# Landmark columns copied at register offsets instead of gathered by a product; loads, weights and TensorE's order rearranged

### What is the reference?

```python
# token mixing: x is (n, c, l, h) = (32, 64, 256, 4)
q, k, v = proj(Wq_w, Wq_b), proj(Wk_w, Wk_b), proj(Wv_w, Wv_b)
ew = jnp.exp(w_bias * local_mask)
ek = jnp.exp(k)
num = jnp.einsum('ts,nsd->ntd', ew, ek * v)
den = jnp.einsum('ts,nsd->ntd', ew, ek)
y = jax.nn.sigmoid(q) * num / den
h = y @ out_w + out_b + _flatten(x)
h = layernorm(h) * ln_g + ln_b
h = jnp.concatenate([h, txt], axis=1)
# landmark attention on query = layernorm(h); 16 heads of 16
Q, K, V = (heads(query @ W.T + b) for W, b in ((Wq, bq), (Wk, bk), (Wv, bv)))
landmarks = K[:, :, landmark_idx, :]
C_Q, C_K = _sq_dists(Q, landmarks), _sq_dists(K, landmarks)
W_sq = C_K[:, :, landmark_idx, :]
Phi_Q, Phi_K = jnp.exp(-C_Q / temperature), jnp.exp(-C_K / temperature)
W_kernel = jnp.exp(-W_sq / temperature) + REG * jnp.eye(NUM_LANDMARKS)
Z = jnp.einsum('bhnk,bhnd->bhkd', Phi_K, V)
Y = jnp.linalg.solve(W_kernel, Z)
out_unnorm = jnp.einsum('bhnk,bhkd->bhnd', Phi_Q, Y)
```

### What does the change do?

For at most 16 landmarks the gathering products after the transposes go. The landmark rows are read into registers of VectorE, which copies 16 columns of the split x, one instruction each, at register offsets. The copies of `t` out of PSUM move from VectorE to ScalarE, the low half of x moves to another place in VectorE's list. The input half of `h` becomes a job ahead of `z`, and the rest of `h` goes behind `v`. At the start the first x is loaded during setup, loads change queues, the value bias is loaded later, and the later part's weights are loaded and split one and two turns later.

```diff
@@ landmark_tables
         def _(sy):
-            for dst, src in loads:
-                sy.dma_start(dst, src).then_inc(loaded, 16)
             for dst, src in token_loads:
                 sy.dma_start(dst, src).then_inc(token_weights, 16)
+            for half in (slice(0, C), slice(C, P)):
+                sy.dma_start(a["x"][half, 0, :, :].rearrange("p l h -> p (l h)"),
+                             ins["x"][0:1].rearrange("n c l -> c (n l)")).then_inc(t.semaphore("a_x_loaded0"), 16)
 
         @block.scalar
         def _(act):
+            for dst, src in loads:
+                act.dma_start(dst, src).then_inc(loaded, 16)
             for dst, src in weights_loads:
                 act.dma_start(dst, src).then_inc(weights, 16)
-            act.wait_ge(weights, 16 * len(weights_loads))
-            for n in "qkv":
-                act.activation(a["attn_w" + n][:, 0, :, :], a["attn_wf" + n][:, :, :], ACT.Copy).then_inc(wa_high, 1)
...
+            act.wait_ge(weights, 16 * len(weights_loads))
+            for n in "qkv":
+                act.activation(a["attn_w" + n][:, 0, :, :], a["attn_wf" + n][:, :, :], ACT.Copy).then_inc(wa_high, 1)
...
@@ systems_phase
-                 + [("ak", 0, 4), ("ak", 1, 4), ("aq", 0, 4), ("aq", 1, 4), ("h", 0, 2)]
-                 + [("v", i, 4) for i in range(NT)] + [("ck", i, 4) for i in range(CH)])
+                 + [("ak", 0, 4), ("ak", 1, 4), ("aq", 0, 4), ("aq", 1, 4)]
+                 + [("v", i, 4) for i in range(NT)] + [("h", 0, 2)] + [("ck", i, 4) for i in range(CH)])
...
+        H_AHEAD = ("z", 0) if slots == SMALL else ("h", 0)
...
-                    for c in range(NT):
+                        mm = pe.transpose(o[:, c * P:(c + 1) * P], XN[:, x.par, c, i * P:(i + 1) * P], t.ident[:, :])
+                    for c in range(NT if slots != SMALL else 0):
                         mm = pe.matmul(o[:, T:T + P], XN[:, x.par, c, i * P:(i + 1) * P], t.gather[:, c, :],
...
-                    pe.wait_ge(free["xt"].sem, free["xt"].upto(x))
+                    if stage == "ak" and slots == SMALL:
+                        pe.wait_ge(xl_made.sem, xl_made.upto(x))
+                    else:
+                        pe.wait_ge(free["xt"].sem, free["xt"].upto(x))
...
+            stages = [(skew, step_of[stage](i)) for stage, i, skew in order]
+            stages.insert(next(n for n, job in enumerate(order) if job[:2] == H_AHEAD), (2, h_input))
+            pipeline(pe, stages, peel=8)
...
-                pipeline(act, [(2, exp_k), (2, exp_q), (5, kernels_k), (4, norm2), (3, norm1), (4, take_xt),
-                               (5, kernels_q), (4, take("ak")), (4, take("aq")), (0, split_x), (4, take_v), (0, high_weights)],
+                pipeline(act, [(2, exp_k), (2, exp_q), (5, kernels_k), (4, norm2), (3, norm1), (5, take_turned(act)), (4, take_xt),
+                               (5, kernels_q), (4, take("ak")), (4, take("aq")), (0, split_x), (4, take_v), (2, high_weights)],
...
+            def landmark_columns(x):
+                ve.wait_ge(free["xt"].sem, free["xt"].upto(x))
+                for k, row in enumerate(landmark_rows):
+                    ve.tensor_copy(XT[:, :, :, T + k:T + k + 1], XT[:, :, :, bass.ds(row, 1)]).then_inc(xl_made.sem, 1)
...
-                near = near[2:] + near[:2]
+                near = near[2:] + near[1:2]
...
-            pipeline(ve, head + dev[11:] + [(2, denominator)] + [(5, clamp("cq", i)) for i in range(CH)] + [
-                (5, take_turned), (4, low_xt), (2, inverse(0)), (2, inverse(1)), (2, y)] + near + [
+            pipeline(ve, head + dev[11:] + known[:2] + [(2, denominator)] + gap + known[2:3] + [(5, clamp("cq", i)) for i in range(CH)] + [
+                *turned, (4, low_xt), *columns, (2, inverse(0)), (2, inverse(1)), (2, y)] + near + [
```

More of the change, by code:

```diff
@@ L163, in landmark_tables @@
         spread = sb("spread", [NL, hpc, slots])
-        hot = sb("hot", [NL, T])
+        hot = sb("hot", [NL, T]) if slots != SMALL else None
         both = sb("both", [NL, 2])
@@ L183, in landmark_tables @@
         weights_loads += [(a[name][:, :], ins[name].broadcast_to([P, M])) for name in ("ln_g", "ln_b")]
-        weights_loads += [(a["bvz"][h % hpc * slots:(h % hpc + 1) * slots, h // hpc, 0:DA],
-                           ins["bv"][:, h * DA:(h + 1) * DA].broadcast_to([slots, DA])) for h in range(HA)]
         weights = t.semaphore("a_weights")
@@ L252, in _ @@
             ve.memset(a["bvz"][:, :, DA:R], 0.0)
-            link(ve.memset(t.gather[:, :, :], 0.0))
+            if slots != SMALL:
+                link(ve.memset(t.gather[:, :, :], 0.0))
             ve.wait_ge(loaded, 16 * len(loads))
@@ L262, in _ @@
             link(ve.tensor_copy(spread[:, :, :], pick[:, 0:slots].unsqueeze(1).broadcast_to([NL, hpc, slots])))
-            link(ve.tensor_scalar(hot[:, :], iota[:, :], token[:, 0:1], None, ALU.is_equal))
+            if slots != SMALL:
+                link(ve.tensor_scalar(hot[:, :], iota[:, :], token[:, 0:1], None, ALU.is_equal))
             link(ve.tensor_copy(both[:, 0:1], count[:, 1:2]))
@@ L267, in _ @@
             ve.wait_ge(product, 1)
-            for c in range(NT):
-                link(ve.tensor_copy(t.gather[:, c, 0:slots], t.banks[1][:, c * slots:(c + 1) * slots]))
+            if slots == SMALL:
+                link(ve.tensor_copy(t.rows[:, :], t.banks[1][0:1, 0:slots]))
+            else:
+                for c in range(NT):
+                    link(ve.tensor_copy(t.gather[:, c, 0:slots], t.banks[1][:, c * slots:(c + 1) * slots]))
             link(ve.tensor_copy(t.reg[:, 0:2], t.banks[2][:, 0:2]))
@@ L285, in _ @@
             ve.wait_ge(weights, 16 * len(weights_loads))
-            ve.tensor_scalar(a["bvz"][:, :, 0:DA], a["bvz"][:, :, 0:DA], t.reg[:, 1:2], None, ALU.mult)
             ve.tensor_copy(a["maskf"][:, :, :], a["mask8"][:, :, :].bitcast(U8)).then_inc(mask_ready, 1)
@@ L296, in _ @@
                       start=True, stop=True)
-            for c in range(NT):
-                mm = pe.matmul(t.banks[1][:, c * slots:(c + 1) * slots], hot[:, c * P:(c + 1) * P],
-                               pick[:, 0:slots], start=True, stop=True, skip_group_check=True)
+            if slots == SMALL:
+                mm = pe.matmul(t.banks[1][0:1, 0:slots], token[:, :], pick[:, 0:slots], start=True, stop=True)
+            else:
+                for c in range(NT):
+                    mm = pe.matmul(t.banks[1][:, c * slots:(c + 1) * slots], hot[:, c * P:(c + 1) * P],
+                                   pick[:, 0:slots], start=True, stop=True, skip_group_check=True)
             mm.then_inc(product, 1)
@@ L519, in systems_phase @@
         b_low = sem("b_weights_low")
+        bvz_loaded, bvz_made = sem("bvz_loaded"), sem("bvz_made")
         x_loaded = [sem(f"x_loaded{i}") for i in range(2)]
@@ L537, in systems_phase @@
         xt_high = Signal(sem("xt_high"), 2)
+        xl_made = Signal(sem("xl_made"), slots)
+        XW = T if slots == SMALL else TL
         high = {"ak": Signal(sem("k_high"), 2), "aq": Signal(sem("q_high"), 2)}
@@ L549, in systems_phase, with take_turned, step @@
         w_made = Signal(sem("w_made"), 1)
+        def take_turned(eng):
+            def step(x):
+                for i in range(NT * TB):
+                    eng.wait_ge(ready["t"].sem, ready["t"].upto(x, i))
+                    if x.follows(1):
+                        eng.wait_ge(ready["z"].sem, ready["z"].upto(x, back=1))
+                    dst, src = PN[:, i // TB, i % TB * TW:(i % TB + 1) * TW], ring.bank("t", i)[:, 0:TW]
+                    copy = eng.activation(dst, src, ACT.Copy) if slots == SMALL else eng.tensor_copy(dst, src)
+                    copy.then_inc(free["t"].sem, 1)
+            return step
         @block.sync
@@ L553, in load_x @@
             def load_x(x):
+                if isinstance(x.s, int) and x.s == 0:
+                    return
                 if x.follows(2):
@@ L588, in store_z, with load_value_bias @@
                     .then_inc(z_stored[x.par], 16)
+            def load_value_bias(x):
+                if isinstance(x.s, int) and x.s == 0:
+                    for h in range(HA):
+                        sy.dma_start(BVZ[h % hpc * slots:(h % hpc + 1) * slots, h // hpc, 0:DA],
+                                     ins["bv"][:, h * DA:(h + 1) * DA].broadcast_to([slots, DA])).then_inc(bvz_loaded, 16)
             def load_weights(x):
@@ L612, in _ @@
             if solver:
-                pipeline(sy, [(3, load_txt), (7, store_z), (0, load_x), (0, load_weights), (4, store_h), (6, store_w),
+                pipeline(sy, [(3, load_txt), (7, store_z), (0, load_x), (1, load_weights), (1, load_value_bias), (4, store_h), (6, store_w),
                               (6, store_pq), (0, load_group, 6)], peel=10, unrolled=True)
             else:
-                pipeline(sy, [(3, load_txt), (7, store_z), (0, load_x), (4, store_h), (6, store_w), (6, store_pq)],
```

(59 more changed lines are left out.)

### What does the profiler show before the change?

The page is one execution under the profiler, slowest core; times in us unless marked ns, Lnnn a source line. Parts: engine busy times, 40 slices in busy tenths (PEclk is TensorE's granted clock), DMA queues, the critical chain, the costliest instruction groups (busy, mean ns, idle before and its releaser), DMA issues.

```text
span 1719.3 us, 34891 instructions
## 1 busy us (share of the span) xinstructions
PE 1623.6 (94%) x11116; PEld 1583.4 (92%) x11116; DVE 1334.1 (78%) x4362; ACT 834.5 (49%) x1680; POOL 443.3 (26%) x534
## 2 busy tenths in 40 slices
PE   1599999999999999998599999999999999999997
PEld 1499999999999999998599999999999999999996
DVE  2478888888889888897678888888888877667673
ACT  1476677676677776666233333333333333333331
POOL 1344444444454544443210110101101101011010
PEclk9999999999999999999699999999999999999998
DMA  4211222211222211201200102101111011011110
GB/s 118 79 55 53 70 69 67 73 52 55 69 69 72 69 48 59 88 27 58 67 28 30 57 30 64 56 28 56 51 37 56 28 56 59 28 56 39 46 38 21
DMA packets 73659, 93.67 MB, mean 54 GB/s; under 512 B 32318, under 2 KB 51712, under 8 KB 73568
## 3 DMA queue, kind: packets, MB, share of 16 engines
q1 hardware_dynamic: 71616, 91.05, 17.8%
q10 hardware_dynamic: 1952, 1.66, 0.4%
HBM read 53.30 MB, written 39.39 MB: 54 GB/s over the span
## 4 chain that ended last, share of the span: by engine, by line
PE 49%; DVE 1%; ACT 0%; DMA 0%; issue 0%; SPq 0%; DVEq 0%
PE bank L406 37%; PE bank L1573 3%; PE bank L1526 3%; PE bank L1514 2%; PE bank L1546 2%; PE bank L1559 1%; PE bank L1592 1%; DMA b_pq<-pq_spill 0%; DVE b_o L1698 0%; DVE b_zt L1742 0%; ACT b_xn L1647 0%; DVE b_nr L1694 0%; DVE b_zg L1810 0%; DVE b_st L1756 0%; ACT b_zt L1611 0%
## 5 line engine op out<-in xcount | busy, mean ns | idle before, releaser
L406 PE MATMUL bank<-w,b_hid 128*128 128x284 f32 x2304 | 324.1, 297 | 0.0
L406 PE MATMUL bank<-b_xt,w 128*128 128x384 f32 x1536 | 317.6, 342 | 0.0
L406 PEld LDWEIGHTS bank<-w,b_hid 128*128 128x128 f32 x2304 | 309.1, 189 | 0.0
L406 PEld LDWEIGHTS bank<-b_xt,w 128*128 128x128 f32 x1536 | 268.1, 189 | 0.0
L1638 ACT ACTIVATE b_hid<-bank 128x384 fp32r<-128x384 f32 x256 | 125.8, 492 | 259.6 <-PE bank L1573 259.6
L1679 POOL TENSOR_TENSOR b_h<-b_h,bo 128x768 f32<-128x768 f32 x32 | 59.2, 1850 | 611.3 <-DVE b_ot L1726 611.3
L1716 DVE SCALAR_TENSOR_TENSOR b_hid<-bank,b_hid 128x384 fp32r<-128x384 f32 x256 | 142.2, 556 | 28.8 <-ACT b_hid L1638 27.4
L662 PE MATMUL bank<-a_ew,a_ek 128*128 128x256 f32 x512 | 118.6, 385 | 15.3 <-ACT a_ek L785 15.3
L662 PEld LDWEIGHTS bank<-a_ew,a_ek 128*128 128x128 f32 x512 | 96.6, 193 | 28.4 <-ACT a_ek L785 16.0
L1066 DVE TENSOR_SCALAR a_ck<-bank,a_ln 128x384 f32<-128x384 f32 (+1 forms) x128 | 79.0, 623 | 53.0 <-PE bank L732 53.0
L925 POOL TENSOR_TENSOR a_ll<-a_kt,a_bd 128x128 fp32r<-128x128 f32 x128 | 107.7, 872 | 36.2 <-DVE a_kt L1038 36.2
(11 more groups left out here) (214 smaller groups left out, 3828.3 us busy)
## 6 DMA issues: line engine op xcount, KB each, us to landing
a_x<-in_x SPq DMA_DIRECT2D x64, 256.0 KB, 4.0
h_spill<-a_h SPq DMA_DIRECT2D x32, 384.0 KB, 4.3
pq_spill<-a_pq SPq DMA_DIRECT2D x32, 384.0 KB, 4.2
b_pq<-pq_spill SPq DMA_DIRECT2D x32, 384.0 KB, 3.5
b_h<-h_spill SPq DMA_DIRECT2D x32, 384.0 KB, 3.9
out<-b_out SPq DMA_DIRECT2D x32, 384.0 KB, 2.5
a_h<-in_txt SPq DMA_DIRECT2D x32, 128.0 KB, 2.1
a_pk<-in_w SPq DMA_DIRECT2D x1, 568.0 KB, 3.8
```

The source lines that it names most:

```text
L406: mm = pe.matmul(out, a, b, start=start and n == 0, stop=stop and n == len(passes) - 1)
```

### How fast was the old version?

| | before |
|---|---|
| median of 3 runs (lowest to highest) | 1722.96 us (1721.34 to 1723.96) |
| the profiled execution's own time, its span | 1721.18 us, 1719.3 us |
| busy over the span: TensorE, VectorE, ScalarE, GpSimd | 1623.6, 1334.1, 834.5, 443.3 us |
| busy from 0 to 60 us: TensorE, VectorE, ScalarE | 8.68, 13.42, 17.81 us |
| busy from 400 to 600 us: TensorE, VectorE, ScalarE | 200.00, 176.01, 143.40 us |
| start of one turn's query products (`aq`) and of the next | 425.11 and 448.59 us |

### What happened to the run time?

New time over old: 1.047, so slower.

| | before | after |
|---|---|---|
| median (lowest to highest) | 1722.26 us (1721.34 to 1723.96) | 1804.5 us (1797.35 to 1807.52) |
| ratio, 95% interval | | 1.047 (1.0436 to 1.0505) |
| span of the profiled execution | 1719.3 us | 1804.4 us |
| granted TensorE clock over the span | 0.987 | 0.945 |
| busy: TensorE, VectorE, ScalarE, GpSimd | 1623.6, 1334.1, 834.5, 443.3 us | 1658.6, 1360.0, 853.1, 433.6 us |

The change made the kernel 4.7% slower. TensorE does fewer instructions and is busy longer.

A forecast was written before the change was run, and what follows sets the result against it. The prediction took TensorE's own work to set each turn in the first half. From 1723 us, 35 us for longer turns less 15 us at the start gave 1743 us; it forecast 1741 us, range 1708 to 1772, 0.68 slower.

The forecast's parts named there:

- The gather is worth 1.34 us a turn because TensorE has no idle time: First half, TensorE: dropping the landmark gather, two groups of 0.67 us, would alone cut the 23.48 us turn to 22.14 us.
- The projections wait about 1.6 us for split and value copies: Before the next key and value projections: distances, 2.05 us, cover part of ScalarE's 3.65 us; TensorE stands about 1.6 us.
- The 16 column copies take 1.1 to 2.4 us and hold TensorE 0.3 to 1.5 us, likeliest 0.9: Before the key product: VectorE's copies at 0.07 to 0.15 us each, partly covered by output products' input half and moments' products.
- A turn becomes about 24.65 us: First half's pipeline: gather saving and both waits together lengthen each turn by 1.17 us, some 35 us over 30 turns.
- The start saves about 15 us: Before the first exponentials, at 58.48 us: x loaded during setup and weights' conversion moved back save about 15 us.

### Why was the prediction wrong?

The direction and the wait that it named were right; the sum missed the clock. Forecast were 1741 us, 1708 to 1772; measured were 1804.5 us, 1.047 of before (1.0436 to 1.0505).

**The main cause.** With the value products ahead of the output products, ScalarE's split of the next x, which waits for the output products, comes late, and the value copies behind it in ScalarE's list free the bank of the next key and value projections late. TensorE stands 1.75 us a turn, and in most turns its granted clock then falls: in one, from 427.10 to 435.60 us, it was 0.60, most of that time 1.2 instead of 2.4 GHz. With ScalarE's value copies moved ahead of the split, and nothing else changed, the kernel took 1684.86 instead of 1804.5 us.

The parts follow from the traces. From the fourth sample's first exponentials to the last of the 32nd sample, 28 turns, the kernel before took 658.8 us (106.54 to 765.3) and the changed one 743.3 us (110.22 to 853.5). With the value copies moved it took 621.3 us, and with 15 products on constants put into TensorE's wait, 677.4 us. In all of these but the changed kernel the granted clock was 1.00 over these turns (from 110 us on). So over these turns:

- all the rest of the change gains 37.5 us (658.8 - 621.3), 1.34 us a turn;
- the wait costs 56.1 us (677.4 - 621.3), 2.0 us a turn;
- the lower clock costs 65.9 us (743.3 - 677.4);
- the start costs 3.7 us (110.22 - 106.54), and the sum, 88.2 us, is the delay of the last exponentials (853.5 - 765.3). Behind them the changed kernel is 3 us shorter, which leaves the 85.1 us between the two spans.

Point by point:

- *The gather is worth 1.34 us a turn because TensorE has no idle time.* Right in the main: with no wait left for the value copies the 28 turns were shorter by 1.34 us each, what the column copies cost included.
- *The projections wait about 1.6 us for split and value copies.* Right: 1.75 us idle, by the chain that was named. In one turn the split started 0.45 us after TensorE had gone on from the output products to the distances, the split took 3.04 us and the first value copy 0.42 us, where the forecast had 0.2, 3.1 and 0.35 us. That is 3.91 us, of which the distances covered some 2.0 us. So the projections started 1.9 us late, near the 2.0 us a turn that the wait cost; 1.75 us of it the profile shows as idle.
- *The 16 column copies take 1.1 to 2.4 us and hold TensorE 0.3 to 1.5 us, likeliest 0.9.* Too dear: they took 1.24 us, starting some 0.07 us apart. The key products began 1.54 us after the moments' products in a turn at the lower clock and 1.72 us (549.69 to 551.41) in one at full clock, against 1.36 us before. That leaves at most 0.2 to 0.36 us of standing instead of 0.9.
- *A turn becomes about 24.65 us.* This step failed. It added waits to durations at full clock, as though TensorE would go on at full clock after standing; what the wait does to the clock was put at nothing. Where the clock held, the turn took 24.2 us; where it fell, 27.3 to 27.8 us, and that was in 18 of the 26 turns from 149.41 to 839.49 us. The same products came 0.21 us apart instead of 0.11.
- *The start saves about 15 us.* This missed too. The first exponentials came 22.6 us earlier, at 35.87 instead of 58.48, but by the fourth sample nothing was left. The next splits waited 13.51 and 11.60 us for the output products (10.35 and 7.35 before), the weights' conversion still stood between the turns, and the clock was low there (0.68 from 60 to 100 us, against 0.96 before). Of the 26.3 us lost on the way (22.6 and 3.7), about half belongs to the split's wait for the output products: with the split waiting for the input half of `h` alone, the fourth exponentials came at 97.37 us, 12.9 us earlier than in the changed kernel and 9.2 us earlier than before the change, and the kernel took 1707.84 us. With the value copies moved ahead of the split they came at 108.15, so the order of the copies has little to do with it. How the other half divides between the conversion and the clock was not taken apart.

With the wait filled by products, and so at full clock in the full turns, the kernel took 1741.34 us. That this is the forecast figure is chance in part: turns of 24.16 us instead of 24.65 and a start that saved nothing offset each other.

The Trainium skill, "TensorE: Matmul & The Clock Gate", section "A second HAM failure mode: psum-queue depth-cycling", tells of a kernel whose short idle times between groups of products, from cycling through PSUM banks, made the clock swing between its two levels, and says that throughput is lost by it. The trace agrees: the idle time here was a wait for a PSUM bank, and most turns took 27.4 us instead of 24.2.

The Trainium skill, "Perfetto Trace Analysis", section "Optimization Strategy", reads a gap that repeats on the engine that should be full as a possible sign of too few buffers. Here the gap of 1.75 us repeated from turn to turn and a bank was what TensorE waited for, but no bank was added to remove it: an earlier copy, by one move in ScalarE's list, did.

### What carries over to other kernels?

Before moving a job on the fullest engine, list who waits for that job and what stands behind the waiter in its own list: here the output products released a split of 3.04 us, and the copy that TensorE needed next stood behind it. A wait put on a TensorE that had none is to be priced twice, once for the time that it stands and once for slower products after it; here the second part, 66 us, was larger than the first, 56 us. And time won at the start of a pipeline is to be followed to the first full turns before it is counted: here 22.6 us had become a loss of 3.7 us by the fourth sample.

### What was not expected of the hardware?

- Idle time of 1.75 us a turn took the granted clock from 1.00 down to 0.60 over the next 8.5 us in one turn, and left it at 1.00 in others. In the kernel whose split waits for the input half of `h` alone, of two turns with a wait of 0.56 us the first held 1.00 and took 22.97 us, and the next, at 0.93, took 24.63 us. What decides between the two stays open.
- Work that nobody needs made the kernel faster: 15 products a turn of some 0.12 us on constants in the wait took 1804.5 us down to 1741.34 us.
- VectorE copies at register offsets cost no more than other small instructions: 16 of them, four elements in each of 128 partitions, took 1.24 us together, some 0.07 us from start to start, and two small independent instructions without such offsets (128x2, at 434.96 us in the kernel before) started 0.08 us apart.
